# Two programs in one block: an early load of the flag and one common end

## The diff under test

Both programs are now written into one block, which closes once. Each engine loads the flag into a register at the end of its part of the main program (VectorE right behind the instruction that writes it). The branch over the general program stays where each engine's part of that program begins, with no common end before it. The wait for the four stores moves: inside the skipped part for all engines, and for SyncE also to the very end.

```diff
-def fast_layers(nc, outer, run_flag, run_ready, stored, adj, ...
+def fast_layers(nc, outer, block, run_flag, run, stored, adj, ...
-        block = ctx.enter_context(nc.Block())
+        run_ready = sem("run_ready")
+
+        def load_run(eng, name):
+            run[name] = eng.alloc_register(name + "_run")
+            eng.wait_ge(run_ready, 1)
+            eng.reg_load(run[name], run_flag[0:1, 0:1])
...
                 sp.dma_start(out[:, part, :], xs[:, part, :]).then_inc(stored, 16)
-            sp.wait_ge(stored, 16 * Q)
+            load_run(sp, "sp")
...
             pool.tensor_tensor(xs[:, :, :], xs[:, :, :], bias_1[:, None, :].to_broadcast((P, S, F)), ALU.add)\
                 .then_inc(bias_added, 1)
+            load_run(pool, "pool")
...
             act.activation(WH[:, 2 * BANK:3 * BANK], ps[:, 2, :], ACT.Copy).then_inc(wh_out, 1)
+            load_run(act, "act")
...
             dve.tensor_copy(run_flag[:, 0:1], ps[0:1, 4, 0:1]).then_inc(run_ready, 1)
+            load_run(dve, "dve")
...
                 last.then_inc(projected, 1)
-
-
-def general_layers(nc, run_flag, run_ready, fast_stored, adj, ...
+            load_run(pe, "pe")
+
+
+def general_layers(nc, block, run, fast_stored, adj, ...
-        def asked(eng, name):
-            reg = eng.alloc_register(name)
-            eng.wait_ge(run_ready, 1)
-            eng.wait_ge(fast_stored, 16 * Q)
-            eng.reg_load(reg, run_flag[0:1, 0:1])
-            return reg
-        block = ctx.enter_context(nc.Block())
         @block.sync
         def _(sp):
-            run = asked(sp, "sp_run")
-            with sp.If_ne(run, 0):
+            with sp.If_ne(run["sp"], 0):
+                sp.wait_ge(fast_stored, 16 * Q)
...
+            sp.wait_ge(fast_stored, 16 * Q)
...
         @block.vector
         def _(dve):
-            run = asked(dve, "dve_run")
-            with dve.If_ne(run, 0):
+            with dve.If_ne(run["dve"], 0):
+                dve.wait_ge(fast_stored, 16 * Q)
```

More of the change, by code:

```diff
@@ L12 @@
 FP8 = mybir.dt.float8e4
-F32R = mybir.dt.float32r
 I32 = mybir.dt.int32
@@ L56, with fast_layers @@
 WIE, WHE, GAT, WHN = (n * G for n in range(4))
-def fast_layers(nc, outer, run_flag, run_ready, stored, adj, adj_diag, x, WT, a2, wie, wie_neg, whe, win, whn, bie, bhe, bin_, bhn, w1, b1, out):
+def fast_layers(nc, outer, block, run_flag, run, stored, adj, adj_diag, x, WT, a2, wie, wie_neg, whe, win, whn, bie, bhe, bin_, bhn, w1, b1, out):
     assert MAX_NEIGH + 1 < FLAG - 1
@@ L982, in _, with general_layers @@
                 last.then_inc(projected, 1)
-def general_layers(nc, run_flag, run_ready, fast_stored, adj, adj_diag, x, WT, a2, wie, wie_neg, whe, win, whn, bie, bhe, bin_, bhn, w1, b1, out):
+            load_run(pe, "pe")
+def general_layers(nc, block, run, fast_stored, adj, adj_diag, x, WT, a2, wie, wie_neg, whe, win, whn, bie, bhe, bin_, bhn, w1, b1, out):
     GV, GA, GP = 13, 2, 10
@@ L1178, in _ @@
                 sp.nop()
+            sp.wait_ge(fast_stored, 16 * Q)
         @block.gpsimd
         def _(pool):
-            run = asked(pool, "pool_run")
-            with pool.If_ne(run, 0):
+            with pool.If_ne(run["pool"], 0):
+                pool.wait_ge(fast_stored, 16 * Q)
                 for ap, value in ((c_eps, EPS), (c_half, -0.5), (c_scale, SCALE), (c_neg, -1.0), (ident[:, :], 1.0),
@@ L1308, in _ @@
         def _(act):
-            run = asked(act, "act_run")
-            with act.If_ne(run, 0):
+            with act.If_ne(run["act"], 0):
+                act.wait_ge(fast_stored, 16 * Q)
                 act.wait_ge(consts, N_CONST)
@@ L1806, in _ @@
         def _(pe):
-            run = asked(pe, "pe_run")
-            with pe.If_ne(run, 0):
+            with pe.If_ne(run["pe"], 0):
+                pe.wait_ge(fast_stored, 16 * Q)
                 def mm(dst, lhsT, rhs, start=False, stop=False):
@@ L2031, in graph_layers @@
     with ExitStack() as outer:
+        stored = outer.enter_context(nc.semaphore("fast_stored"))
         run_flag = outer.enter_context(nc.sbuf_tensor("run_flag", [1, 2], I32))
[L2033 to L2036, removed]
+        block = outer.enter_context(nc.Block())
+        run = {}
+        fast_layers(nc, outer, block, run_flag, run, stored, *args)
+        general_layers(nc, block, run, stored, *args)
 _ORDER = ["adj", "adj_diag", "x", "WT", "a2", "wie", "wie_neg", "whe", "win", "whn", "bie", "bhe", "bin", "bhn", "w1", "b1"]
```

## What the kernel has to compute

```python
h = relu(layernorm(x))
x = x + L0(h, adj, adj, ...)     # (A > 0) @ h, (A < 0) @ h, A-weighted attention, two GRU cells
h = relu(layernorm(x))
support = h @ weight
mask = adj != 0
rank = cumsum(mask, axis=1); deg = rank[:, -1:]
k = minimum(deg, 100); pos = rank - (deg - k)
w = mask * where(pos > 0, 0.5 ** (k - pos), 0.0)
x = x + w @ support + bias
```

## Where the time went without the edit

| what | value |
|---|---|
| median of 3 runs | 367.58 us (365.94 to 368.14) |
| the profiled execution | 366.77 us |
| its span | 364.0 us |
| TensorE busy | 333.7 us (92%) |
| VectorE busy | 270.6 us (74%) |
| bytes moved by the main DMA queue | 71.76 MB |

### One profiled run, no edit

The page is one execution under the profiler, slowest core; times in us unless marked ns, Lnnn a source line. Parts: engine busy times, 40 slices in busy tenths (PEclk is TensorE's granted clock), DMA queues, the critical chain, the costliest instruction groups (busy, mean ns, idle before and its releaser), DMA issues.

```text
span 364.0 us, 7517 instructions
## 1 busy us (share of the span) xinstructions
PE 333.7 (92%) x2732; PEld 178.7 (49%) x2734; DVE 270.6 (74%) x629; ACT 257.2 (71%) x256; POOL 195.7 (54%) x378
## 2 busy tenths in 40 slices
PE   1899999999999999999999995679999999998890
PEld 0445455555544445554445574345555545544460
DVE  3357877777777777777776867979999999997331
ACT  4557876867678676767676859728898898989400
POOL 6133644364436343544352000389997999999950
PEclk9999999999999999999999999889999999999996
DMA  7989999999999999999995050020020000000003
GB/s 273 345 327 411 397 369 349 348 349 349 349 349 347 350 348 350 346 348 346 349 350 213 0 119 0 0 59 2 3 59 2 2 2 1 3 2 0 2 13 111
DMA packets 13400, 72.28 MB, mean 199 GB/s; under 512 B 2928, under 2 KB 3504, under 8 KB 5168
## 3 DMA queue, kind: packets, MB, share of 16 engines
q1 hardware_dynamic: 13360, 71.76, 54.1%
HBM read 68.60 MB, written 1.05 MB: 191 GB/s over the span
## 4 chain that ended last, share of the span: by engine, by line
PE 63%; POOL 18%; SPq 4%; issue 4%; DVE 3%; ACT 3%; DMA 2%; POOLq 0%; ACTq 0%
PE ps L766 63%; POOL rs_nm L313 3%; POOL h_s L317 2%; POOL stage_b L330 2%; SPq L203 2%; POOL stage_b L328 2%; POOL stage_b L324 2%; POOL rs_nm L311 2%; POOL rest L326 2%; DMA tiles<-in_adj 2%; POOL h_s L314 1%; POOL h_s L319 1%; POOL rs_nm L316 1%; DVE signs L612 1%; ACT counts L411 1%
## 5 line engine op out<-in xcount | busy, mean ns | idle before, releaser
L361 ACT ACTIVATE signs<-tiles 128x2048 fp8e4<-128x2048 f32 x64 | 121.8, 1904 | 48.3 <-DVE tiles L553 44.8
L766 PE MATMUL ps<-signs,stage_b 128*64 128x512 fp8e4 (+1 forms) x1092 | 133.3, 382 | 0.5 <-POOL stage_b L330 0.3
L766 PE MATMUL ps<-tiles,h 128*64 128x512 f32 x512 | 123.9, 600 | 8.4 <-DVE tiles L553 7.4
L766 PEld LDWEIGHTS ps<-signs,stage_b 128*64 128x64 bf16 x1092 | 72.1, 111 | 73.9 <-issue 35.9
L766 PEld LDWEIGHTS ps<-tiles,h 128*64 128x64 f32 x512 | 43.0, 138 | 50.8 <-issue 43.5
L277 POOL TENSOR_TENSOR stage_b<-h,ones 128x64 bf16<-128x64 f32 x32 | 17.2, 538 | 80.5 <-PE ps L766 78.7
L502 DVE TENSOR_SCALAR signs<-signs 128x1024 uint16<-128x1024 uint16 x64 | 27.2, 425 | 40.5 <-PE ps L766 40.5
L517 DVE TENSOR_TENSOR signs<-room_t,signs 128x1024 uint16<-128x1024 uint16 x64 | 46.8, 731 | 0.0
L612 DVE TENSOR_TENSOR signs<-room_t,signs 128x1024 uint16<-128x1024 uint16 x64 | 46.0, 764 | 0.7 <-ACT room_t L397 0.7
L411 ACT ACTIVATE signs<-signs,flag_off 128x2048 int16<-128x2048 uint8 x20 | 39.5, 1994 | 6.8 <-PE ps L766 4.7
L766 PE MATMUL ps<-counts,stage_b 128*64 128x512 bf16 x228 | 27.9, 394 | 6.0 <-issue 6.0
(11 more groups left out here) (122 smaller groups left out, 378.8 us busy)
## 6 DMA issues: line engine op xcount, KB each, us to landing
tiles<-in_adj SPq DMA_DIRECT2D x64, 1024.0 KB, 4.9
tiles<-tiles SPq DMA_DIRECT2D x16, 128.0 KB, 2.4
out<-xs SPq DMA_DIRECT2D x4, 256.0 KB, 2.1
xs<-in_x SPq DMA_DIRECT2D x1, 960.0 KB, 8.4
cell_w<-in_wie SPq DMA_DIRECT2D x2, 48.0 KB, 7.3
cell_w<-in_whe SPq DMA_DIRECT2D x2, 48.0 KB, 5.9
cell_w<-in_whn SPq DMA_DIRECT2D x2, 48.0 KB, 5.5
xs<-in_x SPq DMA_DIRECT2D x1, 64.0 KB, 2.0
```

Source lines behind the costliest of these rows:

```text
L361: act.activation(signs[:, it * (2 * N) + u * TW:it * (2 * N) + (u + 1) * TW].bitcast(FP8), tiles[:, u * TW:(u + 1) * TW], ACT.Sign, accum_ ...
L766: return pe.matmul(dst, lhsT, rhs, start=start, stop=stop, skip_group_check=True)
```

## Forecast, written ahead of the run

The prediction took the serial tail behind VectorE's last add as the bound: its branch at 355.7 us plus 4.2 us to drain put the end at about 360.1 instead of 363.9 us, 3.8 less; forecast 363.6 us, range 362.2 to 365.4.

## Timing with the edit

New time over old: 0.9854, so faster.

| | before | after |
|---|---|---|
| median | 367.53 us (6 runs, 365.94 to 368.62) | 362.08 us (6 runs, 361.18 to 363.26) |
| ratio | | 0.9854 (95% interval 0.9832 to 0.9876) |
| the profiled execution | 366.77 us | 362.41 us |
| its span | 364.0 us | 360.3 us |

The change makes the kernel 1.5% faster, 5.5 us by the medians. The profiled executions differ by 4.4 us, their spans by 3.7 us: part of the gain lies outside the span, which one pair of profiles does not size well.

The account below looks back on a forecast made before the run.

Parts of the forecast that it names:

- the mechanism: In the last 8 us: without the 358.8 us barrier and with early flag loads, engines branch earlier, ending 3.8 us sooner.
- the sum: At the kernel's end: last common end at about 360.1 us instead of 363.9, 3.8 us less, giving 363.6 us.
- allowances: In VectorE's code fetch: fewer fetches beside it may spare up to 0.9 us; stores beside it may cost half a microsecond.
- code fetching: Behind the branches over the general program: code fetched after a far jump, TensorE's branch taking 3.35 us.
- the two terms of the end: In the tail: VectorE's 4.2 us from branch to drain ends at 359.9 us; stores land by 358.5 us.
- The feared miss of SyncE's load loop: In SyncE's load loop: shifted code misses, 3.35 us apiece, two giving about 370 us; slower by over 1%: 0.03.

## Afterwards

### Why the forecast had the mechanism and missed the size

**The main cause.** In the kernel before, three engines jumped over the general program together, after the stores had landed and a common end had passed: from there to the last end it took 5.1 us. With the general program cut to one instruction, and the order left as it was, the kernel took 362.20 us, against 367.95 us beside it: these far jumps are the cost. The change takes them off the end. Each engine jumps when it has issued its last work (GpSimd 8.6 us, TensorE 1.6 us ahead of VectorE), and VectorE's own jump runs while the stores land. Holding the other engines' jumps back to the end of VectorE's last add, with all else of the change in place, gave 366.67 us where the kernel before took 368.07 us beside it: of the gain of 5.5 us 1.4 us was left.

**The step that failed: the sum.** The forecast took the 3.8 us by which the last instruction would move, and subtracted them from the measured time of 367.58 us, as if the rest outside the span were fixed. (That gives 363.8 us; it said 363.6, and names only allowances, up to 0.9 us less and half a microsecond more, for the difference.) The span did as forecast: the end was put at 360.1 us, and the six runs after have a mean span of 360.1 us. But the time outside the span, the execution's time less its span, fell too, from 3.6 us (mean of 19 runs of the kernel before) to 2.0 us. The one profile before could not show it: it had 2.8 us there, where 32 later runs of that kernel had 2.9 to 4.2. So the gain is 364.2 - 360.1 = 4.0 us inside (from the unrounded means) and 1.6 us outside, 5.6 us in these means and 5.5 us by the medians; the forecast had 3.9 against the same median before, 367.53 us. That put 362.08 us just below the range of 362.2 to 365.4 us.

**What the time outside the span hangs on.** It fell to 1.8 us in the kernel before when only the length of the jumps was cut, and rose from 2.0 to 3.3 us in the changed kernel when the jumps were made together near the end (3.4 us in the kernel before beside it). It belongs to the far jumps, then, and not to the second block or the flag loads. No record lies out there, so what the engines do in it was not seen.

**Right: what the long jumps are, as far as the runs show it.** The forecast read code fetching from a 3.35 us branch of TensorE and from 4 us of silence behind the short branches of GpSimd and VectorE. With the jumps short, VectorE went from branch to drain in 0.2 us, and the instruction queues were gone from the transfers. The Trainium skill says in "Runtime: NRT & Kernel Launch", section "Instruction fetch mechanics", that a taken branch to code that is not loaded has to wait until a DMA has fetched it; the trace agrees, with 3.35 us for TensorE's branch over the whole program and 0.34 us over one instruction. How the fetch fills that time is not shown: in the kernel before, five instruction packets moved between 360.2 and 360.8 us, and then no transfer of any queue until 363.5 us, though TensorE's branch ended only at 363.0 us and VectorE's drain came at 363.7 us. ScalarE and SyncE paid nothing like it (0.4 us from branch to drain for ScalarE in the kernel before); why was not tried.

**Wrong, but cancelled: the two terms of the end.** The forecast had VectorE's jump at 4.2 us set the end, with the stores landed by 358.5 us. The jump took 3.5 us and was through at 359.5 us; the stores set the end, at 359.9 us, 1.0 us later than their old landing time would give from the last add. How much of that the fetches beside them cost is open: with the changed kernel's jumps short the tail was 0.66 us less, but store landings of 2.1 and of 2.5 to 2.7 us both occur in kernels whose far jumps do not run beside the stores. One term was put too long and the other too short; it was luck that the end of the span came out right.

**Not foreseen: neither half of the change is worth much alone.** Moving the waits but keeping the common end in the middle gave a ratio of 0.9988 (0.9956 to 1.0019); one block with early loads but the stores waited for ahead of the branch gave 0.9976 (0.9942 to 1.0011). Either way the three jumps still start together, at the middle end or at the landing of the stores. Only with both obstacles gone does each engine jump at its own time. The feared miss of SyncE's load loop did not come: the main program's last add started at 356.02 us, against 355.65 us.

### What to carry to other kernels

In this kernel a branch over the large skipped program cost 2.6 to 5.7 us on GpSimd, TensorE and VectorE; look for such a branch in the rows of the engines' queues behind the last work, where nothing counts as busy. Let each engine make such a jump as soon as it alone is through, ahead of any wait for stores and with no common end before it, and look for jumps that start together. Compare the time less the span as well: here it lay between 1.8 us, with short jumps, and 3.6 us, with three far jumps together near the end.

### What the runs showed of the hardware

GpSimd's far jump took longer the more ran beside it: 2.6 us alone in the changed kernel, 4.1 us (359.4 to 363.5) beside two others in the kernel before, 3.5 us beside two others with the stores waited for first, and 5.7 us beside two others and the stores. TensorE's does not follow as plainly: 3.35 and 4.3 us beside two others with the stores landed, 4.2 us beside VectorE's and the stores, 5.6 us beside two others and the stores. What delays them is not shown. Where all three jumps and the stores came together, one store landed 5.8 us after its issue, against 2.1 us for every store of the kernel before. A load of the flag from SBUF into a register took 0.47 to 0.54 us on every engine of the kernel before, and 0.6 to 0.8 us when all five made it while the stores were moving.
